# A macaron block (FFN, local attention, FFN) on eight cores: token mixing from PSUM with one SBUF input, far values summed by three additions, another order of the work

### Which function is being tuned?

```python
x = x + 0.5 * ffn(layernorm(x))
x = x + attention(layernorm(x))
x = x + 0.5 * ffn(layernorm(x))

def ffn(x):                       # W_r, W_k, W_v: 256x256; mu_r, mu_k: 256
    x_prev = concatenate([zeros, x[:-1]])         # the token before
    xr = mu_r * x + (1.0 - mu_r) * x_prev
    xk = mu_k * x + (1.0 - mu_k) * x_prev
    r = sigmoid(xr @ W_r.T)
    return r * (square(relu(xk @ W_k.T)) @ W_v.T)

def attention(x):                 # 16 heads of 16 channels
    q, k, v = heads(x @ qkv_w.T + qkv_b)
    # offsets: 0..32 ("near") and 48, 64, 96, 128, 192, 256, 384 ("far")
    for i, o in enumerate(OFFSETS):
        logits[i] = (q . shift(k, o)) / 4 * (1 + q . scale_embed[i]) + pos_bias[i]   # -1e30 where pos < o
    p = softmax(logits over the 40 offsets)
    out = sum_i p[i] * shift(v, OFFSETS[i]) * if_gain
    return (out * sigmoid(x @ gate_w.T + gate_b)) @ out_w.T + out_b
```

### What was edited?

1. Mixing: ScalarE scales psX by (1 - mu) for both mus and both halves of the channels, four activations of 128x128, into `other` (one buffer for both FFNs). VectorE then computes xk and xr = psX * mu + other of the token before, with psX read from PSUM. f_xT and dx are gone, and with dx a GpSimd instruction for each tile. psX is free for the next transpose when VectorE has mixed.
2. Far values: three additions in place in fpv (3, 2 and 1 rows of 256 channels) instead of the reduction over seven.
3. The order: a table with one number for each part and tile. It can now change from tile to tile, and all engines have a new list. GpSimd's list has lost the part `diff`.

```diff
-            nc.scalar.activation(f_xT[f][:, :, 1 + t * P:1 + (t + 1) * P], chunks(psX[:, 0, :]), ACT.Copy)\
-                .then_inc(S["x_emptied"], 1)
+            if f == 0 and t == 0:
+                act.wait_ge(S["nmu"], 2)
+            if f == 1:
+                act.wait_ge(S["f0_mix"], min(t + 2, NT))
+            for i in range(2):
+                for ch in range(DC):
+                    last = nc.scalar.activation(other[:, i, ch, 1 + t * P:1 + (t + 1) * P],
+                                                psX[:, 0, ch * P:(ch + 1) * P], ACT.Copy, scale=nmu[:, i, ch:ch + 1])
+            last.then_inc(S[f"f{f}_other"], 1)
...
         def ffn_mix(f, t):
-            dve.wait_ge(S[f"f{f}_dx"], t + 1)
+            dve.wait_ge(S[f"f{f}_other"], t + 1)
             wait(dve, S[f"f{f}_R"], t - 1)
...
                     last = nc.vector.scalar_tensor_tensor(
-                        dst[:, f, t % 2, ch, :], dx[:, f, t % 2, ch, :], mu[:, ch:ch + 1],
-                        f_xT[f][:, ch, t * P:(t + 1) * P], ALU.mult, ALU.add)
+                        dst[:, f, t % 2, ch, :], psX[:, 0, ch * P:(ch + 1) * P], mu[:, ch:ch + 1],
+                        other[:, i, ch, t * P:(t + 1) * P], ALU.mult, ALU.add)
             last.then_inc(S[f"f{f}_mix"], 1)
...
-        def ffn_diff(f, t):
-            pool.wait_ge(S["x_emptied"], X_USE[f"f{f}_T", t] + 1)
-            wait(pool, S[f"f{f}_mix"], t - 1)
-            nc.gpsimd.tensor_tensor(dx[:, f, t % 2, :, :], f_xT[f][:, :, 1 + t * P:1 + (t + 1) * P],
-                                    f_xT[f][:, :, t * P:(t + 1) * P], ALU.subtract).then_inc(S[f"f{f}_dx"], 1)
...
         def far_sum(t):
             dve.wait_ge(S["fpv"], t + 1)
             wait(dve, S["o_ps"], t - 1)
-            nc.vector.tensor_reduce(ftok[:, t % 2, :], fpv[:, :, :].rearrange("p o d -> p d o"),
-                                    AX.X, ALU.add).then_inc(S["ftok"], 1)
+            nc.vector.tensor_tensor(fpv[:, 0:3, :], fpv[:, 0:3, :], fpv[:, 3:6, :], ALU.add).then_inc(S["fsum"], 1)
+            dve.wait_ge(S["fsum"], 2 * t + 1)
+            nc.vector.tensor_tensor(fpv[:, 0:4:3, :], fpv[:, 0:2, :], fpv[:, 2:7:4, :], ALU.add).then_inc(S["fsum"], 1)
+            dve.wait_ge(S["fsum"], 2 * t + 2)
+            nc.vector.tensor_tensor(ftok[:, t % 2, :], fpv[:, 0, :], fpv[:, 3, :], ALU.add).then_inc(S["ftok"], 1)
...
+def wait_x_free(pe, S, part, t):
+    if X_USE[part, t] > 0:
+        before, u = X_ORDER[X_USE[part, t] - 1]
+        pe.wait_ge(S["a_xT" if before == "a_T" else f"{before[:2]}_mix"], u + 1)
...
         def transpose_x(part, x, t):
-            wait(pe, S["x_emptied"], X_USE[part, t])
+            wait_x_free(pe, S, part, t)
...
-STAGES = (
-    ((0.000, 27.795, 88.607, 117.549, 167.770, 192.393, 225.184, 295.108),
-     {"f0_stats": 11.367, "f0_nrm": 42.534, "f0_norm": 66.884, "f0_T": 87.864, "f0_xT": 91.739, "f0_diff": 108.195,
...
+PLACES = {
+    "f0_nrm": (-270.123, -32.640, 15.723, 83.935, 94.193, 175.559, 211.321, 275.306),
+    "f0_stats": (-234.535, -190.826, -159.498, -25.242, 65.984, 78.711, 132.193, 218.006),
...
+    "f1_mix": (615.730, 670.255, 796.296, 824.913, 961.652, 972.151, 1091.329, 1143.377),
...
 def place(part, t):
-    for begins, parts in STAGES:
-        if part in parts:
-            return begins[t] + parts[part]
+    return PLACES[part][t]
```

More of the change, by code:

```diff
@@ L63, in wait @@
         eng.wait_ge(sem, value)
-STAGES = (
[4 rows of a table removed]
[L75 to L89, removed]
[4 rows of a table removed]
-)
+PLACES = {
[8 rows of a table added]
+    "a_stats": (166.829, 235.717, 342.224, 347.786, 409.715, 446.862, 504.293, 563.798),
+    "f0_act": (169.689, 188.681, 253.390, 304.738, 351.176, 385.460, 442.728, 506.716),
+    "f0_v": (169.808, 193.679, 298.528, 325.912, 404.474, 436.801, 473.577, 516.038),
+    "zero": (182.577,),
+    "a_nrm": (207.978, 283.686, 348.581, 399.532, 488.984, 521.127, 582.197, 595.983),
+    "sstore": (220.799, 382.215, 452.359, 517.893, 534.465, 594.659, 642.080, 718.395),
+    "vstore": (272.613, 393.456, 441.805, 516.820, 576.726, 625.817, 675.896, 783.032),
+    "a_norm": (287.361, 313.705, 375.741, 399.880, 444.634, 497.643, 551.738, 601.953),
+    "a_T": (290.692, 335.716, 413.562, 463.185, 481.644, 546.776, 555.508, 602.884),
+    "a_xT": (297.810, 348.550, 407.927, 459.446, 518.165, 539.196, 577.602, 605.032),
+    "near": (309.338, 411.403, 459.884, 521.040, 537.187, 618.311, 678.281, 718.799),
[3 rows of a table added]
+    "prod": (338.635, 400.821, 474.871, 528.727, 569.710, 588.838, 627.810, 697.595),
+    "kbd": (349.126, 406.139, 435.107, 503.368, 536.551, 597.871, 622.900, 673.055),
+    "vg": (351.149, 396.949, 448.831, 514.180, 552.000, 595.774, 628.719, 686.946),
+    "ssb": (351.428, 413.515, 469.851, 520.920, 555.010, 608.546, 636.381, 684.298),
+    "scores": (358.081, 426.265, 469.019, 526.273, 559.887, 598.491, 643.039, 691.299),
+    "mask": (361.471, 409.022, 460.577),
+    "ob": (362.657, 367.064, 419.001, 424.892, 563.245, 598.763, 716.288, 858.463),
+    "gate": (366.284, 419.993, 498.396, 524.645, 568.007, 609.053, 641.976, 734.155),
+    "V": (374.321, 392.792, 453.343, 499.334, 541.389, 570.867, 638.694, 685.031),
+    "far": (377.155, 412.464, 453.952, 519.207, 555.087, 598.263, 661.944, 700.542),
+    "fsb": (383.087, 423.739, 469.044, 520.565, 558.950, 612.605, 645.305, 701.419),
+    "mult": (386.048, 448.037, 490.363, 533.586, 570.308, 615.271, 675.186, 730.675),
+    "farT": (390.832, 440.150, 489.952, 547.100, 586.748, 613.579, 670.699, 717.797),
+    "bias": (392.364, 451.939, 500.512, 535.583, 570.790, 623.854, 681.296, 743.566),
+    "vload": (393.455, 441.804, 502.590, 563.789, 607.853, 666.367, 760.902, 911.532),
+    "mx": (405.216, 461.146, 500.789, 548.507, 576.868, 630.992, 682.509, 744.778),
+    "sub": (406.198, 466.030, 509.058, 548.614, 582.042, 655.130, 693.560, 766.503),
+    "flg": (406.646, 458.108, 510.817, 530.640, 599.243, 623.456, 679.062, 762.657),
+    "qs": (412.238, 438.983, 498.036, 537.409, 594.371, 639.630, 662.310, 709.381),
+    "sum": (419.771, 470.497, 518.155, 554.944, 595.046, 655.704, 710.354, 773.458),
+    "rcp": (422.815, 483.546, 521.337, 559.473, 602.310, 672.500, 723.708, 788.933),
+    "pstore": (424.387, 510.972, 528.906, 585.454, 631.860, 698.675, 773.739, 991.906),
+    "exp": (434.617, 496.279, 528.916, 578.587, 615.903, 667.260, 711.163, 780.144),
+    "vp": (440.906, 570.325, 598.825, 634.995, 691.126, 720.646, 780.506, 797.732),
+    "p": (445.296, 488.659, 529.394, 566.492, 614.009, 677.270, 728.731, 791.883),
+    "ftok": (467.437, 514.164, 548.744, 614.742, 654.733, 721.862, 804.910, 909.973),
+    "fpv": (489.682, 567.282, 586.907, 615.779, 694.571, 699.471, 832.252, 883.669),
+    "pload": (504.693, 521.738, 544.235, 631.859, 679.837, 761.899, 917.638, 1091.805),
+    "at": (517.688, 551.368, 585.409, 656.586, 728.735, 792.101, 876.755, 967.622),
+    "x_att": (522.394, 565.657, 604.033, 691.490, 763.093, 839.307, 923.978, 990.329),
+    "pv": (533.973, 591.045, 609.420, 662.398, 735.845, 798.775, 862.884, 933.055),
+    "f1_stats": (535.641, 575.609, 694.247, 719.234, 824.960, 849.348, 940.580, 1034.219),
+    "out": (547.638, 595.630, 617.808, 692.359, 785.629, 811.139, 915.912, 1011.513),
[10 rows of a table added]
+}
@@ L114, in earlier @@
     return sum(place(other, u) < place(part, t) for u in range(NT))
-X_USE = {use: n for n, use in enumerate(order("f0_T", "f1_T", "a_T"))}
+X_ORDER = order("f0_T", "f1_T", "a_T")
+X_USE = {use: n for n, use in enumerate(X_ORDER)}
+def wait_x_free(pe, S, part, t):
+    if X_USE[part, t] > 0:
+        before, u = X_ORDER[X_USE[part, t] - 1]
+        pe.wait_ge(S["a_xT" if before == "a_T" else f"{before[:2]}_mix"], u + 1)
 def build(nc, x_in, out, c, s_dram, p_dram, v_dram):
@@ L144, in build @@
         f_xn = sb("f_xn", [P, 2, 2, D])
-        f_xT = [sb(f"f{f}_xT", [P, DC, 1 + N]) for f in range(2)]
-        dx = sb("dx", [P, 2, 2, DC, P])
+        other = sb("other", [P, 2, DC, 1 + N])
+        nmu = sb("nmu", [P, 2, DC])
         xr = sb("xr", [P, 2, 2, DC, P])
@@ L206, in build @@
         S = {n: sem(n) for n in """ident_loaded mu_loaded wk_loaded wrv_loaded att_loaded late_loaded mhalf
-            zeros still_zero token_zero windows_zero dram_zeros scaled wo_scaled bias_ready x_filled x_emptied
+            zeros still_zero token_zero windows_zero dram_zeros scaled wo_scaled bias_ready x_filled a_xT nmu
             a_st a_mv a_ve a_rstd a_shift a_xn qk_ps vg_ps qT kT kbd gate v_ready v_stored vp
             v_moved0 v_moved1 s_ps ssb s_stored near0 near1 prod far_ps far_sb farT_ps far_lg qs_ps mult biased mx
-            shifted ex sm rs p_ready p_stored pk0 pk1 fpv ftok o_ps at out_ps
+            shifted ex sm rs p_ready p_stored pk0 pk1 fpv fsum ftok o_ps at out_ps
             ob_added x_att stored""".split()}
         for f in range(2):
```

(37 more changed lines are left out.)

### What does the profiler show before the change?

The page is one execution under the profiler, slowest core; times in us unless marked ns, Lnnn a source line. Parts: engine busy times, 40 slices in busy tenths (PEclk is TensorE's granted clock), DMA queues, the critical chain, the costliest instruction groups (busy, mean ns, idle before and its releaser), DMA issues.

```text
span 200.4 us, 4438 instructions; the slowest of 8 cores (191.4 to 200.4 us)
## 1 busy us (share of the span) xinstructions
PE 169.3 (84%) x1626; PEld 128.7 (64%) x1626; DVE 151.1 (75%) x277; ACT 89.6 (45%) x233; POOL 115.4 (58%) x132
## 2 busy tenths in 40 slices
PE   7896891499893892599999999998598997999993
PEld 7685791388583581476766667576455673968881
DVE  5659945002879995794999989899988899897333
ACT  2545802749374590266456374445243151321620
POOL 8639607939376878238938948917935714712300
PEclk9999998569999998568888888888678888888888
DMA  4995630024134947776765874968265535401011
GB/s 71 238 276 179 189 115 25 9 108 113 46 121 120 122 123 169 91 172 160 95 185 154 100 215 121 166 144 165 34 193 146 64 107 73 140 1 55 1 54 52
DMA packets 48637, 23.59 MB, mean 118 GB/s; under 512 B 36808, under 2 KB 44584, under 8 KB 48616
## 3 DMA queue, kind: packets, MB, share of 16 engines
q1 hardware_dynamic: 48616, 23.31, 49.9%
HBM read 13.57 MB, written 9.73 MB: 116 GB/s over the span
## 4 chain that ended last, share of the span: by engine, by line
PE 32%; DVE 19%; DMA 18%; SPq 14%; issue 10%; ACT 4%; POOL 1%; DVEq 0%; POOLq 0%
DMA lg<-scores 9%; PE psK L780 4%; PE psV L887 4%; DMA ob<-out_bias 4%; DMA probabilities<-ex 3%; PE psK L768 3%; SPq L281 3%; PE psK L771 3%; SPq L293 3%; DVE xk L397 3%; PE psQ L786 3%; PE psQ L906 3%; DVE sm L473 3%; PE psS L835 2%; DVE ftok L491 2%
## 5 line engine op out<-in xcount | busy, mean ns | idle before, releaser
L559 POOL TENSOR_TENSOR prod<-kT,qT 128x512 f32<-128x512 f32 (+1 forms) x24 | 36.1, 1539 | 6.6 <-ACT qT L659 3.6
L491 DVE TENSOR_REDUCE ftok<-fpv 128x256 f32<-128x1792 f32 x8 | 27.2, 3403 | 0.0
L829 PE MATMUL psS<-kbd,qT 64*32 64x128 f32 x64 | 8.4, 337 | 21.0 <-DVE lg L442 14.2
L572 POOL TENSOR_TENSOR fpv<-Vm,ex 128x512 f32<-128x512 f32 x16 | 19.5, 1238 | 9.1 <-DVE ex L484 9.1
L525 POOL TENSOR_TENSOR f_rstd<-f_mv,mhalf 128x1 f32<-128x1 f32 x16 | 10.8, 672 | 19.6 <-DVE f_mv L378 19.5
L786 PEld LDWEIGHTS psQ<-a_xT,w 128*128 128x128 f32 x128 | 19.2, 237 | 4.2 <-issue 4.2
L406 DVE SCALAR_TENSOR_TENSOR rv<-th,psK 128x256 f32<-128x256 f32 x16 | 6.7, 416 | 19.7 <-PE psK L780 19.7
L786 PE MATMUL psQ<-a_xT,w 128*128 128x128 f32 x128 | 20.7, 329 | 0.6 <-DVE X L506 0.6
L619 ACT ACTIVATE f_xn<-X,f_shift,f_rstd 128x256 f32<-128x256 f32 x16 | 9.6, 602 | 23.2 <-POOL f_shift L527 23.2
L397 DVE SCALAR_TENSOR_TENSOR xk<-dx,muk,f_xT 128x128 f32<-128x128 f32 x32 | 14.2, 485 | 7.0 <-POOL dx L544 7.0
L780 PE MATMUL psK<-wv,ka 128*128 128x256 f32 x64 | 18.8, 421 | 0.7 <-ACT ka L637 0.5
(11 more groups left out here) (84 smaller groups left out, 381.1 us busy)
## 6 DMA issues: line engine op xcount, KB each, us to landing
scores<-ssb SPq DMA_DIRECT2D x8, 512.0 KB, 3.2
pk<-probabilities SPq DMA_DIRECT2D x24, 128.0 KB, 3.4
lg<-scores SPq DMA_DIRECT2D x8, 264.0 KB
probabilities<-ex SPq DMA_DIRECT2D x8, 264.0 KB, 6.0
Vm<-values SPq DMA_DIRECT2D x8, 256.0 KB, 4.0
w<-w_qkvg SPq DMA_DIRECT2D x1, 1024.0 KB, 8.3
probabilities<-pk SPq DMA_DIRECT2D x2, 512.0 KB
values<-V SPq DMA_DIRECT2D x8, 128.0 KB, 2.9
```

The source lines that it names most:

```text
L491: nc.vector.tensor_reduce(ftok[:, t % 2, :], fpv[:, :, :].rearrange("p o d -> p d o"), AX.X, ALU.add).then_inc(S["ftok"], 1)
L559: last = nc.gpsimd.tensor_tensor(prod[:, :, k:k + n, :], keys, qT[:, t % 2, :, :].unsqueeze(2) .to_broadcast([P, DC, n, P]), ALU.mult)
L572: last = nc.gpsimd.tensor_tensor(fpv[:, k:k + n, :].rearrange("p o (h d) -> p o h d", d=HD), src.rearrange("p o (h d) -> p o h d", d=HD), ...
L829: nc.tensor.matmul(psS[q_rows, r, col:col + half], q, flat(kbd[k_rows, 1 - t % 2, ch, P - SUB:P, :]), start=True, stop=True)
```

### What were the times without the change?

| | kernel before |
|---|---|
| median of 3 runs | 202.39 us |
| span of the profiled execution, slowest core | 200.4 us |
| spans of the eight cores | 191.4 to 200.4 us |
| VectorE busy | 151.1 us (75%), 277 instructions |
| TensorE busy (matmuls) | 169.3 us (84%) |
| GpSimd busy | 115.4 us (58%) |
| ScalarE busy | 89.6 us (45%) |
| VectorE, mixing (L397): xk and xr | 14.2 and 15.6 us |
| VectorE, far sum (L491) | 27.2 us |
| GpSimd, difference dx (L544) | 16 x 633 ns, 10.1 us |
| ScalarE, psX to f_xT (L624), median | 387 ns |
| chain that ended last | PE 32%, VectorE 19%, DMA 18%, SyncE's queue 14%, issue 10%, ScalarE 4% |

### What happened to the run time?

The kernel now needs 3.1% less time.

The kernel after the change took 195.71 us (median of 5 runs, 194.43 to 196.43), the kernel before 202.05 us in the same number of runs; the ratio is 0.9685, 95% interval [0.9621, 0.9749], so 3.1% or 6.3 us faster. Some runs are longer because the cores of one die had a lower granted clock, so the ratios leave them out, and where kernels are compared the span of the middle core (the median of the eight) stands beside the time.

A forecast was written before the change was run, and what follows sets the result against it. VectorE's list was taken to bound 60 to 180 us, with TensorE close behind. Gains of 7 to 8 us there and 1 us in the last stretch gave 202.4 - 8.5 = 194 us; predicted 194.5 us, range 188.5 to 202.

The forecast's parts named there:

- VectorE's list bounds the stretch from 60 to 180 us: From 60 to 180 us VectorE falls from 108.9 to about 93 us busy; 7 to 8 of 16 us gained, TensorE then binding.
- The far sum's saving: Three additions for VectorE's reduction save 1.2 us a tile, 9.6 us over eight tiles, nearly all from 60 to 180 us.
- Ahead of 60 us loads and the first score trips bound: Before 60 us, loads and the first score trips, not VectorE, set the time; no gain was counted there.
- The sizes of the single savings: Far sum 2.2 us a tile with waits; VectorE's mixing about 0.3 us an instruction; ScalarE some 0.9 us more a mixing.
- 1 us in the last stretch: In the last stretch, the shorter step from psX to mixed tile, one engine fewer, gains 1 us.
- The way to slower: psX held until VectorE has mixed stalls TensorE's next transpose: 24 tiles at 0.5 us more, giving 206 us; slower 0.13.
- the sum of 8.5 us: Total forecast gain: 7 to 8 us from VectorE's lighter work plus 1 us in the last stretch, taken from 202.4 us.

### Why the time came out as it did

The prediction was 194.5 us in a range of 188.5 to 202 and the time was 195.71 us, but the way to it was another than forecast.

**The main cause.** The gain is an earlier start of the attention's first tile, whose scores VectorE scales at 42.8 in place of 50.9 us, and two parts of the change make it. One is the order: GpSimd's addition of the output bias to tile 0 no longer stands ahead of other work while the last load lands, where it had held GpSimd for 7.57 us and ScalarE for 8.47 us. Moved back alone, it made the changed kernel 204.54 us, 8.8 us slower, with the first scores scaled 9.9 us later. Moved alone in the old kernel, it gave 3.9 us. The other is the mixing with one input from PSUM and no GpSimd step. With the old mixing in the new lists the kernel was 6.0% slower (11 to 12 us), the first scores 5.5 us later, the seven steps from the first tile's scaling to the last tile's 2.1 us longer, and the stretch behind it 3.8 us. The new lists with the old mixing and reduction were 3.9% slower than before, so the new lists need the new mixing. (In both of these kernels GpSimd's differences stood at places chosen for them, so a part of their time may be due to that.)

**The gain does not need the new lists.** The old kernel with the old mixing, the two bias additions moved and the three additions for the reduction came to a span of 190.5 us on the middle one of its eight cores (197.26 us on the slowest). The whole change came to 189.7 us and the kernel before to 196.7 us by the same measure. One edit of GpSimd's order and one of the far sum so reach nearly all of it. The new mixing in the old lists was not run.

**VectorE's list bounds the stretch from 60 to 180 us, and of its 16 us less work 7 to 8 us are gained until TensorE binds.** This is the step that failed. VectorE's saving came and was even larger: busy 108.9 of 120 us before, 85.4 after, where 93 was forecast. But seven steps from tile to tile took 104.6 us before and 108.0 after: nothing was gained there. A step runs from the store of the scores over their load to VectorE's scaling, and over the next tile's scores to the next store. VectorE came late behind the load by 0.69 us a step before and 0.13 after, in the mean over all cores. That is 4 us in seven steps, all that could be had from VectorE there, and it was had. But the load took 6.33 us before and 7.23 after, 6 us more in seven steps. A busy share of 91% showed that VectorE was nearly full, not that it was alone at the bound. After the change the steps are bound by the trip of the scores through DRAM: with the store of the probabilities cut to a thirty-third, which takes transfers away and no compute engine's work, the seven steps fell from 104.4 to 99.0 us in the median over the cores. TensorE, busy 104.2 of 120 us before and 107.4 after, has its share of a step in the 4.0 us from the scaling to the next store, which stayed.

**The far sum's saving, "nearly all within the bound stretch".** It was put in the wrong place. In the old kernel the three additions left the seven steps as they were (102.0 and 102.3 us in the median over the cores). They shortened the stretch behind the last scaled scores from 42.9 to 40.1 us, and the middle core's span by 3.1 us, where 9.6 us of work were counted. In the whole change that stretch isn't shorter in the median over the cores, 43.0 us, and why is open. In the new lists with the old mixing the additions were worth 1.6 us of the middle core's span, with overlapping intervals of the times.

**Ahead of 60 us loads and the first score trips bound, and no gain was counted there.** The place of the bound was right and its weight missed. The wait of 7.57 us for out_bias stood in the trace of before, in front of an addition that wasn't due, and the new table moved that addition. The term was left out of the sum, and it was the largest one.

**The sizes of the single savings.** The far sum was forecast at 2.2 us a tile with its waits and took 2.07 us busy, where the reduction took 3.40. The mixing was forecast at about 0.3 us an instruction and took 0.34. ScalarE was forecast to be busy 0.9 us more a mixing and was busy 10.9 us more in 16, 0.7 each. These were near, but the mixing's worth wasn't its size. In the old trace its mean of about 0.5 us hid a median of 346 ns and single ones up to 1915 ns beside GpSimd's products. With the earlier start of the moved bias addition alone, one such slow mixing (4.8 us in place of 1.1) came to stand ahead of the first tile's scores.

**"1 us in the last stretch."** It was 1.6 us from the last scaled scores to the end on the slowest core, and nothing in the median over the cores (42.9 and 43.0 us), so this term isn't borne out.

**The way to slower, TensorE at the next transpose while psX is held.** It hardly came: TensorE waited 3.2 us in three places for the mixing in all 24 transposes, where 12 us were put as the danger.

That the sum of 8.5 us came near the measured 6.3 us is then luck, two errors that cancel: some 8 us wrongly placed in the middle, and 8.1 us at the start left out.

**What stays open.** In the changed kernel with the old mixing, the 5.5 us ahead of the first scores go with two mixings slowed beside GpSimd (3.1 and 5.7 us). The 5.9 us behind them go with the step over GpSimd, and its part and that of the places chosen for the differences were not separated. Why the loads of the scores became longer is open: 6.3 to 6.7 us in the kernels with the old lists, 7.2 to 7.4 us with the new ones, also with the store of the probabilities cut to a thirty-third. The new list issues the window loads right behind that load, the old one ahead of it; that wasn't tried.

### What carries over to other kernels?

Where a loop passes a transfer there and back, measure the step from tile to tile by one event that every tile passes, before counting an engine's busy share as the bound; and look how late the engine comes behind the transfer: VectorE was busy 91% of the time and late by 0.7 of 14.6 us. In lists that each engine runs in order, look for an early instruction that waits for a late load and isn't due: moving one addition that held GpSimd for 7.6 us gave 3.9 us here, while 11 us of VectorE's work saved by the three additions gave some 3 us, and those only at the end. Judge an instruction beside its busiest neighbour and not by its median, and a new order only together with the instructions it was made for.

### What did the runs show of the hardware?

A VectorE instruction with two 128x128 float32 inputs in SBUF took 346 ns in the median, but up to 1915 ns where GpSimd multiplied at the same time. With one of the inputs in PSUM all 64 took 340 to 352 ns, though GpSimd was just as busy beside some of them. The section "Who interferes with whom" of the page "SBUF — State Buffer" of the Trainium skill says that a VectorE instruction with two SBUF inputs contends with a GpSimd instruction that reads SBUF, and one with at most one SBUF input does not. This trace agrees with both halves, by the numbers above. GpSimd's three far products beside the slowed mixing took 4.37 us, and 4.28 us beside the new mixing (at 36.8 us in the kernel after), so VectorE paid nearly all.

Three additions with waits between them (951 + 692 + 425 ns for 768, 512 and 256 elements a partition) beat one reduction over seven with a stride (3403 ns for 1792 elements) by 1.3 us, although they write intermediate sums.
